# Own places for the transposed cross-attention rows and the rows normalised for them, with new instruction orders

## The chip, the core and the metric

The kernel runs on one core of one Trainium2 chip. The metric is the device time of one execution in microseconds (us), the slowest core's, here the only one. Engines are named as in the profile: PE (TensorE, matrix products), DVE (VectorE), ACT (ScalarE), POOL (GpSimd), SP (SyncE, which issues every DMA here).

## What is computed

A four-stage layer over x, 4 batches of 512 rows of 512, with a context `ctx` of 512 rows of 256 for each batch. `LN` is a layer norm, `rms` a root-mean-square norm.

```python
u, B, C, delta = conv/silu/projections of ctx        # 512 channels, 16 states
state = state * exp(delta * A) + delta * u * B       # a scan along the 512 rows
x = x + ((state summed with C) + D * u) * silu(LN(x) transposed)
h = LN(x) + rms(LN(x)) @ wv @ wo                     # behind a router: only where it fires
x = x + where(routed, h + ffn(rms(h)), LN(x))        # hidden width 1408
x = x + LN(x) @ softmax(q @ k.T).T                   # q, k from ctx
x = x + ternary_ffn(LN(x))                           # hidden width 1365, weights in {-1, 0, 1}
```

## The kernel before, in words

**Tiling.** There are 8 blocks `s` of 256 rows, two for each batch. A block goes through four stages: the scan (16 states, each in two halves of two channel groups), the routed FFN ("F", 11 chunks of 128 hidden columns), the cross-attention, and the ternary FFN ("L", 11 chunks). Block s+1's scan runs beside block s's FFNs. Behind the last scan there is nothing left to run beside them.

**Order of the work.** Each engine runs a list written out in full (the table `ORDER`), in that sequence and no other. A word names a step, its number and its block: `S3.1/5` is the second half of state 3 of block 5. An engine waits at a word until the semaphores that the step needs have come, and everything behind it in the list waits too. The words that matter here, with their lines:

- `exp` (ACT, line 789) makes one half's decay factors; `bc` (PE 559, ACT 797) broadcasts a state's B and C; `dbu` and `add` (POOL 1273, 1280) make the scan's input and add its result to `acc`; `S` (DVE 947 and 952) is the scan of one half: two scans and a product. `exp` waits for the `S` before it in the same half.
- `sp` (ACT 770 to 774, DVE 995 to 1003) makes delta; `acc` and `zroot` (ACT 803, 807) start the sum and serve the gate.
- `head` (DVE 1038) forms the scan stage's result as soon as `add15` is done; `y` transposes it (PE 564) and adds it to x (DVE 1044); `hA`, `hR`, `hB`, `hN` normalise it: moments on DVE, a square root on ACT (696), the inverse on DVE, the scaling on ACT (701).
- `a` (PE 520, ACT 837) transposes those rows into `tT`; `at` (PE 583, DVE 1076) multiplies them by wv·wo and writes the result to `dbuf`; `score` (PE 574, DVE 1067) is the router; `hm`, `hmA`, `hmR`, `hmB` make the rms norm, and `h` (PE 520, ACT 840, DVE 1108) transposes it into two 16-bit halves `hh`, `hl`, which lie in `tT`.
- `Fg`, `Fu` (PE 639 to 641), `Ft` (ACT 861), `Fv` (DVE 1114 and 1118), `Fh` (ACT 867), `Fl` (POOL 1286), `Fd` (PE 663 to 665) are one F chunk; `Lg` to `Ld` (PE 644, 645, 668, 670) one L chunk. `ffend`, `l1end` (DVE 1126, 1152) add the result to x.
- `cA`, `cR`, `cB`, `cN` normalise for the cross-attention into `dbuf`; `c` (PE 520, ACT 837) transposes into `cT`, which is `tT`; `xa` (PE 601, DVE 1147) multiplies by the attention matrix `attnT`. `dA` to `dN` and `d` (PE 520, ACT 842, DVE 1108) do the same for the L stage, through `dbuf` into `dh`, `dl`. `e` and `t` make the attention matrix, once for two blocks.

- `cvt` (ACT 882, DVE 1249) splits the F weights into 16-bit halves, `tern` (DVE 1194, 1196) makes the ternary weights from pieces that SP loads one by one, each after the piece before the last is done. SP's `x1load/1` waits until the last `cvt` is done, as the last weight block lies where it writes.

**Shared places.** One buffer, `dbuf`, holds the `at` result of block s+1 and the rows of `cN` and `dN` of block s, and one, `tT`, holds `a`, `c` and `h`. So DVE at `at` waits until PE has done the second `d` of the block before:

```python
elif kind == "at":
    round_done(dve, kind, n, s)
    if s:
        round_done(dve, "d", 1, s - 1)
```

and in PE's list the two `a` of block s+1 stand behind the two `xa` of block s, which read `tT`. The other parts of the same buffer `arena` belong to the FFNs: `dh`, `dl` at columns 1024 to 2047, `tb` at 2048 to 2559, `pb` at 2560 to 3327.

**Tables.** ACT's `Exp` and `Tanh` run from one table, `Sqrt` and `Ln` from one each; `ACT_TABLE_LOAD` changes it and stands in the profile under the line of the function that needs it.

Of the kernel before, what the change touches and what calls it, by code (L numbers as in the profile page):

```python
# [7 lines left out]
ACT = mybir.ActivationFunctionType  # L8
# [6 lines left out]
P = 128  # L15
# [4 lines left out]
T = 256  # L20
# [24 lines left out]
        xp0/0 xp1/0 bdt/0 dl0/0 dl1/0 bc0/0 bc1/0 bc2/0 xp0/1 xp1/1 bc3/0 bdt/1 bc4/0 ws0/0 dl0/1 ws1/0 wvo0/0 dl1/1 wvo1/0  # L45
        bc5/0 wvo2/0 bc6/0 q/1 wvo3/0 k/1 wvo4/0 bc7/0 bc8/0 bc9/0 bc10/0 tmean/0 bc11/0 bc12/0 bc13/0 bc14/0 bc15/0 bc0/1
        bc1/1 e0/1 e1/1 t0/1 e2/1 t1/1 e3/1 bc2/1 y0/0 t2/1 y1/0 xp0/2 t3/1 xp1/2 a0/0 a1/0 at0/0 score/0 at1/0 bdt/2 dl0/2
        dl1/2 bc3/1 h0/0 h1/0 bc4/1 Fg0/0 Fu0/0 Fg1/0 bc5/1 Fu1/0 Fg2/0 Fu2/0 Fd0/0 Fg3/0 Fd1/0 Fu3/0 Fd2/0 Fg4/0 bc6/1
        Fu4/0 bc7/1 Fg5/0 Fd3/0 Fu5/0 bc8/1 Fg6/0 Fd4/0 Fu6/0 bc9/1 Fg7/0 Fd5/0 Fu7/0 Fg8/0 bc10/1 Fu8/0 Fd6/0 Fg9/0 bc11/1
        Fu9/0 Fd7/0 Fg10/0 Fu10/0 Fd8/0 bc12/1 Fd9/0 Fd10/0 bc13/1 bc14/1 c0/0 bc15/1 c1/0 xa0/0 bc0/2 xa1/0 bc1/2 bc2/2  # L50
        y0/1 y1/1 xp0/3 d0/0 xp1/3 d1/0 bc3/2 a0/1 Lg0/0 a1/1 Lu0/0 at0/1 score/1 at1/1 Lg1/0 Ld0/0 Lu1/0 bc4/2 Lg2/0 bdt/3
        Lu2/0 dl0/3 Lg3/0 Lu3/0 Ld1/0 Lg4/0 Ld2/0 Lu4/0 dl1/3 bc5/2 h0/1 h1/1 Lg5/0 Lu5/0 Lg6/0 Lu6/0 Ld3/0 Ld4/0 Lg7/0
        Lu7/0 Ld5/0 q/3 Lg8/0 k/3 Lu8/0 Ld6/0 Lg9/0 Ld7/0 Lu9/0 bc6/2 Lg10/0 bc7/2 Lu10/0 Ld8/0 Fg0/1 Fu0/1 Ld9/0 Fg1/1
        bc8/2 Fu1/1 Ld10/0 Fg2/1 bc9/2 Fu2/1 Fd0/1 Fg3/1 Fd1/1 Fu3/1 Fd2/1 Fg4/1 bc10/2 Fu4/1 Fg5/1 Fd3/1 Fu5/1 bc11/2 Fg6/1
        bc12/2 Fu6/1 Fd4/1 Fg7/1 Fd5/1 Fu7/1 Fd6/1 Fg8/1 bc13/2 Fu8/1 bc14/2 Fg9/1 Fd7/1 Fu9/1 Fd8/1 Fg10/1 bc15/2 Fu10/1
        Fd9/1 bc0/3 Fd10/1 bc1/3 e0/3 e1/3 c0/1 c1/1 bc2/3 xa0/1 xa1/1 y0/2 y1/2 t0/3 e2/3 t1/3 d0/1 a0/2 d1/1 e3/3 a1/2
        Lg0/1 Lu0/1 at0/2 t2/3 Lg1/1 t3/3 at1/2 score/2 Lu1/1 Ld0/1 Lg2/1 xp0/4 Lu2/1 Ld1/1 Lg3/1 xp1/4 Lu3/1 bc3/3 h0/2
        Lg4/1 Lu4/1 Ld2/1 h1/2 bc4/3 Lg5/1 Lu5/1 bdt/4 Lg6/1 Ld3/1 Lu6/1 Ld4/1 Lg7/1 Ld5/1 Lu7/1 dl0/4 Lg8/1 Ld6/1 Lu8/1
        Ld7/1 Lg9/1 dl1/4 Lu9/1 bc5/3 Lg10/1 bc6/3 Lu10/1 Ld8/1 Fg0/2 Fu0/2 Ld9/1 bc7/3 Fg1/2 Fu1/2 Ld10/1 Fg2/2 Fd0/2 Fu2/2
        Fd1/2 Fg3/2 bc8/3 Fu3/2 Fd2/2 Fg4/2 bc9/3 Fu4/2 Fg5/2 Fd3/2 Fu5/2 bc10/3 Fg6/2 Fu6/2 Fd4/2 Fg7/2 Fd5/2 Fu7/2 bc11/3  # L60
        Fg8/2 Fd6/2 Fu8/2 Fd7/2 Fg9/2 bc12/3 Fu9/2 bc13/3 Fg10/2 Fd8/2 Fu10/2 bc14/3 Fd9/2 bc15/3 Fd10/2 bc0/4 bc1/4 c0/2
        c1/2 bc2/4 xa0/2 y0/3 xa1/2 y1/3 xp0/5 bc3/4 xp1/5 bc4/4 d0/2 d1/2 Lg0/2 a0/3 Lu0/2 a1/3 Lg1/2 Lu1/2 at0/3 score/3
        Lg2/2 at1/3 Lu2/2 Ld0/2 Lg3/2 Ld1/2 Lu3/2 bc5/4 Lg4/2 Lu4/2 Ld2/2 Lg5/2 Lu5/2 bdt/5 h0/3 Lg6/2 Ld3/2 Lu6/2 Ld4/2
        Lg7/2 h1/3 Lu7/2 Ld5/2 Lg8/2 Ld6/2 Lu8/2 Ld7/2 Lg9/2 dl0/5 Lu9/2 dl1/5 Lg10/2 Ld8/2 Lu10/2 bc6/4 Fg0/3 bc7/4 Fu0/3
        Ld9/2 bc8/4 Fg1/3 Fu1/3 Ld10/2 q/5 Fg2/3 Fd0/3 Fu2/3 k/5 Fg3/3 Fd1/3 Fu3/3 Fd2/3 Fg4/3 bc9/4 Fu4/3 Fd3/3 Fg5/3
        bc10/4 Fu5/3 bc11/4 Fg6/3 Fd4/3 Fu6/3 bc12/4 Fg7/3 Fu7/3 Fd5/3 Fg8/3 Fd6/3 Fu8/3 bc13/4 Fg9/3 Fd7/3 Fu9/3 Fd8/3
        Fg10/3 bc14/4 Fu10/3 bc15/4 Fd9/3 Fd10/3 bc0/5 bc1/5 e0/5 e1/5 c0/3 c1/3 xa0/3 bc2/5 xa1/3 y0/4 y1/4 t0/5 e2/5 t1/5
        d0/3 a0/4 d1/3 a1/4 e3/5 at0/4 Lg0/3 Lu0/3 at1/4 score/4 t2/5 Lg1/3 t3/5 Lu1/3 Ld0/3 Lg2/3 xp0/6 Lu2/3 xp1/6 h0/4
        Lg3/3 Ld1/3 Lu3/3 h1/4 Lg4/3 Ld2/3 Lu4/3 bc3/5 Lg5/3 Ld3/3 Lu5/3 bc4/5 bc5/5 Lg6/3 Ld4/3 Lu6/3 Ld5/3 Lg7/3 bdt/6
        Lu7/3 Ld6/3 Lg8/3 dl0/6 Lu8/3 dl1/6 Lg9/3 Ld7/3 Lu9/3 bc6/5 Lg10/3 Ld8/3 Lu10/3 bc7/5 bc8/5 Fg0/4 Fu0/4 Ld9/3 Fg1/4  # L70
        Fu1/4 Ld10/3 Fg2/4 bc9/5 Fu2/4 Fg3/4 Fd0/4 Fu3/4 Fd1/4 Fg4/4 Fd2/4 Fu4/4 Fd3/4 Fg5/4 bc10/5 Fu5/4 Fd4/4 Fg6/4 bc11/5
        Fu6/4 bc12/5 Fg7/4 Fd5/4 Fu7/4 bc13/5 Fg8/4 Fu8/4 Fd6/4 Fg9/4 Fd7/4 Fu9/4 bc14/5 Fg10/4 Fd8/4 Fu10/4 Fd9/4 bc15/5
        bc0/6 Fd10/4 bc1/6 bc2/6 y0/5 c0/4 c1/4 y1/5 xa0/4 xp0/7 xa1/4 xp1/7 bc3/6 bc4/6 a0/5 a1/5 score/5 d0/4 d1/4 at0/5
# [185 lines left out]
def xattn_ffn_kernel(nc, x, ctxT, inprojT, xprojT, dtT, small, wvT, wo, wg, wu, wd, wqT, wkT, w1T, w3T, w2T, out):  # L259
    with ExitStack() as stack:  # L260
# [100 lines left out]
        def parts_of(m, b):  # L361
# [88 lines left out]
        def down_banks(x, s):  # L450
            return DA if (x, s) == SPARE else D
# [877 lines left out]
```

## Time and profile before

| | us |
|---|---|
| median of 3 runs (lowest, highest) | 1415.77 (1414.74, 1415.89) |
| the profiled execution's own time | 1410.48 |
| its span, first to last instruction | 1408.70 |
| end of the last scan in it | 1246.42 |

The profiled execution is 5.29 us shorter than the median, and 1.78 us of it lie outside the span. A row of a timeline gives the start from the span's first instruction, the duration, the engine, the line, output<-inputs, how many were merged, and in brackets the idle time ahead of it and what ended it.

### The profile page before, as it was taken

Reading aid. Unit: us, or ns where it says so; the run is one execution under the profiler, and the core shown is the slowest. Engines: PE = TensorE matmul, PEld = TensorE weight load, DVE = VectorE, ACT = ScalarE, POOL = GpSimd, SP = SyncE. Lnnn points to the kernel's source line nnn. Section 1 sums busy time; section 2 is a strip of 40 time slices with the busy share of each in tenths; the row PEclk is TensorE's granted clock in tenths of the full one; section 3 lists DMA queues with packets and bytes.
Section 4 is the critical chain, followed back from the end, with each engine's and each line's share of the span. In section 5 each row is a group of like instructions: output and inputs, shape, how many; then the busy total and the mean of one; then the engine's idle time right before and its main releaser. Section 6 shows DMA issues by size and latency. Waiting matters only on the chain. (4 is left out here: it accounts for less than half of the span.)

```text
span 1408.7 us, 17591 instructions
## 1 busy us (share of the span) xinstructions
PE 1008.9 (72%) x5789; PEld 665.6 (47%) x5789; DVE 1170.5 (83%) x1975; ACT 809.9 (57%) x1712; POOL 760.7 (54%) x451
## 2 busy tenths in 40 slices
PE   3264014576688957985799759894899669967998
PEld 2121002354356724663466436572567337735665
DVE  3989999999999987899998996899989969964143
ACT  5469435545666655746666665655676666533252
POOL 0246651269646953489446942697449827940112
PEclk7566555689799988998899869897899889989999
DMA  9114222200000000000001000000001000000000
GB/s 367 66 60 149 58 60 77 65 1 1 30 1 16 31 0 1 1 31 1 30 1 46 1 1 0 2 31 30 1 1 31 1 1 1 31 1 0 1 1 31
DMA packets 20415, 44.31 MB, mean 31 GB/s; under 512 B 2090, under 2 KB 3626, under 8 KB 20324
## 3 DMA queue, kind: packets, MB, share of 16 engines
q1 hardware_dynamic: 20324, 43.18, 9.3%
q8 instruction: 47, 0.77, 0.2%
q14 instruction: 44, 0.36, 0.1%
HBM read 38.98 MB, written 4.19 MB: 31 GB/s over the span
## 5 line engine op out<-in xcount | busy, mean ns | idle before, releaser
L1280 POOL TENSOR_TENSOR acc<-acc,dBu 128x1024 f32<-128x1024 f32 x128 | 312.4, 2441 | 198.1 <-DVE dBu L952 191.5
L1273 POOL TENSOR_TENSOR dBu<-du,bcs 128x1024 f32<-128x1024 f32 x128 | 310.9, 2431 | 129.3 <-DVE du L1009 47.4
L789 ACT ACTIVATE DA<-delta,negA 128x256 f32<-128x256 f32 x512 | 223.2, 468 | 122.2 <-DVE dBu L952 117.6
L1286 POOL TENSOR_TENSOR arena<-arena 128x256 f16<-128x256 f32 (+1 forms) x176 | 126.5, 719 | 244.0 <-ACT arena L867 243.5
L952 DVE TENSOR_TENSOR dBu<-DA,bcs 128x512 f32<-128x512 f32 x256 | 177.1, 692 | 26.7
L947 DVE TENSOR_TENSOR_SCAN DA<-DA,carry,dBu 128x256 f32<-128x256 f32 x256 | 178.1, 741 | 0.8 <-POOL dBu L1273 0.6
L947 DVE TENSOR_TENSOR_SCAN DA<-DA,dBu 128x256 f32<-128x256 f32 x256 | 162.7, 681 | 5.1 <-ACT DA L789 4.3
L1114 DVE SCALAR_TENSOR_TENSOR arena<-arena,GU 128x256 f32<-128x256 f32 (+1 forms) x176 | 72.7, 413 | 69.7 <-ACT arena L861 69.2
L639 PE MATMUL GU<-tT,wg_sb 128*128 128x256 f16 x352 | 97.8, 278 | 12.9 <-DVE arena L1118 6.8
L867 ACT ACTIVATE arena<-arena 128x256 f16<-128x256 f32 (+1 forms) x176 | 71.6, 407 | 54.1 <-DVE arena L1118 53.7
L644 PE MATMUL GU<-arena,w1q 128*128 128x256 f16 (+1 forms) x352 | 86.2, 283 | 19.4 <-DVE arena L1118 16.8
L641 PE MATMUL GU<-tT,wg_sb 128*128 128x256 f16 x352 | 98.1, 279 | 0.0
L640 PE MATMUL GU<-tT,wg_sb 128*128 128x256 f16 x352 | 97.9, 278 | 0.0
L639 PE MATMUL GU<-tT,wu_sb 128*128 128x256 f16 x352 | 96.5, 274 | 0.0
L640 PE MATMUL GU<-tT,wu_sb 128*128 128x256 f16 x352 | 96.3, 274 | 0.0
L641 PE MATMUL GU<-tT,wu_sb 128*128 128x256 f16 x352 | 96.2, 273 | 0.0
L559 PE MATMUL M<-low_rows,sel 96*128 96x256 bf16 x256 | 52.3, 295 | 60.1 <-ACT bcs L797 43.8
L520 PE MATMUL M<-ident,arena 128*128 128x128 f32 x128 | 30.5, 400 | 81.2 <-ACT arena L701 54.8
L645 PE MATMUL GU<-arena,w1q 128*128 128x256 f16 (+1 forms) x352 | 86.2, 283 | 0.0
L644 PE MATMUL GU<-arena,w3q 128*128 128x256 f16 (+1 forms) x352 | 84.7, 280 | 0.0
L645 PE MATMUL GU<-arena,w3q 128*128 128x256 f16 (+1 forms) x352 | 84.1, 278 | 0.0
L797 ACT ACTIVATE bcs<-M 128x512 f32<-128x512 f32 x128 | 74.4, 585 | 16.0 <-PE M L559 15.5
(230 smaller groups left out, 2508.1 us busy)
## 6 DMA issues: line engine op xcount, KB each, us to landing
zst<-in_x SPq DMA_DIRECT2D x4, 1024.0 KB, 5.2
x<-in_x SPq DMA_DIRECT2D x8, 512.0 KB, 3.6
out_dram<-x SPq DMA_DIRECT2D x8, 512.0 KB, 2.8
wd_sb<-in_wd SPq DMA_DIRECT2D x1, 2560.0 KB, 24.5
arena<-in_w2T SPq DMA_DIRECT2D x10, 256.0 KB, 2.6
wg_sb<-in_wg SPq DMA_DIRECT2D x1, 2112.0 KB, 11.3
wu_sb<-in_wu SPq DMA_DIRECT2D x1, 2112.0 KB, 17.0
ctx_sb<-in_ctxT SPq DMA_DIRECT2D x4, 512.0 KB, 4.1
```

The source lines that it names most:

```text
L639: nc.tensor.matmul(GU[c % 2][:, cols], hi, hh[:, d, :], start=(d == 0), stop=False)
L640: nc.tensor.matmul(GU[c % 2][:, cols], hi, hl[:, d, :], start=False, stop=False)
L641: last = nc.tensor.matmul(GU[c % 2][:, cols], lo, hh[:, d, :], start=False, stop=(d == KD - 1))
L644: nc.tensor.matmul(GU[c % 2][0:m, cols], w, dh[:, d, :], start=(d == 0), stop=False)
L645: last = nc.tensor.matmul(GU[c % 2][0:m, cols], w, dl[:, d, :], start=False, stop=(d == KD - 1))
L789: last = nc.scalar.activation(dA[j][:, i, :], delta[s % 2][:, e, :], ACT.Exp, scale=negA[:, e * DS + n:e * DS + n + 1])
L797: nc.scalar.activation(bcs[k % 3][:, :, :], M2, ACT.Copy).then_inc(misc_free[bank], 1)
L947: nc.vector.tensor_tensor_scan(dA[j][:, i, :], dA[j][:, i, :], dBu[k % 3][:, e, :], initial, ALU.mult, ALU.add).then_inc(scan_done, 1)
L952: nc.vector.tensor_tensor(dBu[k % 3][:, 2 * j:2 * j + 2, :], dA[j], c_row, ALU.mult)\
L1273: nc.gpsimd.tensor_tensor(dBu[k % 3][:, :, :], du[:, :, :], b_row, ALU.mult).then_inc(dbu_ready, 1)
L1280: nc.gpsimd.tensor_tensor(acc[:, :, :], acc[:, :, :], dBu[k % 3][:, :, :], ALU.add)\
L1286: nc.gpsimd.tensor_tensor(pl[c % 3][0:m, :], pb[c % 3][0:m, :], ph[c % 3][0:m, :], ALU.subtract)\
```

## The change

The change gives two things places of their own in `arena`. The transposed cross-attention rows `cT` move to columns 1024 to 2047 (where `dh` and `dl` come later), and the rows that `cN` and `dN` write move to `cd_rows` at columns 2048 to 3071 (in `tb` and `pb`). The last blocks, whose FFNs interleave, keep the old places. `at` loses its wait for `d`; the first `c` gains a wait for the end of the ternary conversion, which uses those columns. The five lists are replaced by others that hold the same 3,224 words, each engine the same set in another sequence.

```diff
+        cT = arena[:, 1024:2048].rearrange("p (c n) -> p c n", c=KD)
+        cd_rows = arena[:, 2048:3072].rearrange("p (t n) -> p t n", t=NT)
-        cT, u2, qk = tT, xin[:, :, 0:T], tmp1
+        u2, qk = xin[:, :, 0:T], tmp1
+        def rows_of(kind, s):
+            return cd_rows if s < NBLK - (1 if kind[0] == "c" else 2) else dbuf
+
+        def cT_of(s):
+            return cT if s < NBLK - 1 else tT
                     elif kind == "c":
                         pe.wait_ge(c_ready, s + 1)
-                        transposes(M2, dbuf, n)
+                        transposes(M2, rows_of(kind, s), n)
                     elif kind == "d":
                         pe.wait_ge(d_ready, s + 1)
-                        transposes(M2, dbuf, n)
+                        transposes(M2, rows_of(kind, s), n)
-                            last = nc.tensor.matmul(M[:, :], cT[:, c, n * P:(n + 1) * P], attnT[:, c, :],
+                            last = nc.tensor.matmul(M[:, :], cT_of(s)[:, c, n * P:(n + 1) * P], attnT[:, c, :],
-                        normalise("c", s, x1[half], dbuf, c_ready)
+                        normalise("c", s, x1[half], rows_of(kind, s), c_ready)
-                        normalise("d", s, x1[half], dbuf, d_ready)
+                        normalise("d", s, x1[half], rows_of(kind, s), d_ready)
                     elif kind in ("a", "c"):
-                        nc.scalar.activation((cT if kind == "c" else tT)[:, 2 * n:2 * n + 2, :], M2, ACT.Copy)\
+                        if (kind, s) == ("c", 0):
+                            act.wait_ge(tern_done, len(PIECES))
+                        nc.scalar.activation((cT_of(s) if kind == "c" else tT)[:, 2 * n:2 * n + 2, :], M2, ACT.Copy)\
                     elif kind == "at":
                         round_done(dve, kind, n, s)
-                        if s:
-                            round_done(dve, "d", 1, s - 1)
```

Of the lists, the lines that the text speaks of. On DVE, the new list around `cvt18` and `tern0`, then the boundaries of blocks 1 and 2, 3 and 4, and 5 and 6, and the end of the scans:

```diff
+        S7.0/0 cvt13/0 S7.1/0 cvt14/0 S8.0/0 cvt15/0 sp1/1 cvt16/0 cvt17/0 sp2/1 tmean/0 tmean2/0 S8.1/0 cvt18/0 S9.0/0
+        S9.1/0 tern0/0 S10.0/0 tern1/0 S10.1/0 tern2/0 S11.0/0 tern3/0 S11.1/0 tern4/0 S12.0/0 tern5/0 S12.1/0 tern6/0
...
-        S1.1/3 S2.0/3 d1/1 e3/3 S2.1/3 gate/3 t3/3 Lv0/1 at0/2 at1/2 score/2 hm1/2 Lv1/1 hmA/2 conv0/4 hmB/2 Lv2/1 conv1/4
+        S2.1/3 edge/4 S3.0/3 d0/1 at0/2 t2/3 S3.1/3 score/2 at1/2 hm1/2 d1/1 hmA/2 e3/3 hmB/2 gate/3 Lv0/1 h0/2 t3/3 Lv1/1
...
-        edge/6 hA/4 dB/3 e2/5 hB/4 S1.1/5 S2.0/5 t2/5 d0/3 S2.1/5 d1/3 e3/5 at0/4 gate/5 t3/5 Lv0/3 at1/4 score/4 hm1/4
+        S15.0/4 Fv9/3 S15.1/4 e0/5 Fv10/3 S0.0/5 t0/5 S0.1/5 e1/5 t1/5 head/4 ffend/3 y0/4 cA/3 y1/4 cB/3 hA/4 S1.0/5 hB/4
+        S1.1/5 S2.0/5 xa0/3 S2.1/5 S3.0/5 xa1/3 S3.1/5 S4.0/5 dA/3 at0/4 dB/3 S4.1/5 edge/6 at1/4 score/4 hm1/4 d0/3 hmA/4
...
-        S0.0/7 xa0/5 y0/6 S0.1/7 S1.0/7 xa1/5 y1/6 dA/5 hA/6 dB/5 e2/7 hB/6 S1.1/7 S2.0/7 t2/7 d0/5 S2.1/7 d1/5 e3/7 at0/6
-        gate/7 t3/7 Lv0/5 at1/6 score/6 hm1/6 hmA/6 Lv1/5 hmB/6 Lv2/5 S3.0/7 h0/6 Lv3/5 h1/6 Lv4/5 S3.1/7 Lv5/5 S4.0/7 Lv6/5
+        S1.1/7 ffend/5 cA/5 hB/6 cB/5 t0/7 S2.0/7 S2.1/7 S3.0/7 xa0/5 S3.1/7 S4.0/7 at0/6 S4.1/7 xa1/5 dA/5 score/6 t1/7
+        at1/6 dB/5 hm1/6 hmA/6 d0/5 d1/5 hmB/6 e2/7 S5.0/7 h0/6 Lv0/5 S5.1/7 h1/6 e3/7 Lv1/5 t2/7 gate/7 t3/7 Lv2/5 Lv3/5
...
-        Fv9/6 S14.0/7 Fv10/6 S14.1/7 S15.0/7 S15.1/7 ffend/6 cA/6 head/7 cB/6 y0/7 y1/7 hA/7 hB/7 xa0/6 xa1/6 dA/6 dB/6
-        score/7 d0/6 d1/6 at0/7 at1/7 hm1/7 Lv0/6 hmA/7 Lv1/6 Lv2/6 hmB/7 h0/7 h1/7 Fv0/7 Fv1/7 Fv2/7 Fv3/7 Fv4/7 Fv5/7
+        S15.0/7 S15.1/7 Fv7/6 head/7 Fv8/6 Fv9/6 y0/7 y1/7 hA/7 Fv10/6 hB/7 ffend/6 cA/6 cB/6 at0/7 score/7 at1/7 hm1/7
+        hmA/7 hmB/7 xa0/6 xa1/6 h0/7 h1/7 dA/6 dB/6 Fv0/7 Fv1/7 d0/6 Fv2/7 Fv3/7 Fv4/7 Fv5/7 d1/6 Fv6/7 Fv7/7 Fv8/7 Fv9/7
```

On PE, the end; on ACT, the first line, the boundary of blocks 5 and 6, and the new list's `hR/7`; on SP, the second and third lines of the list:

```diff
-        Fd4/6 Fu6/6 bc13/7 Fg7/6 Fu7/6 Fd5/6 Fg8/6 Fd6/6 Fu8/6 Fd7/6 Fg9/6 bc14/7 Fu9/6 bc15/7 Fg10/6 Fd8/6 Fu10/6 Fd9/6
-        Fd10/6 y0/7 y1/7 c0/6 c1/6 xa0/6 xa1/6 a0/7 a1/7 score/7 d0/6 d1/6 at0/7 Lg0/6 at1/7 Lu0/6 Lg1/6 Lu1/6 Lg2/6 Lu2/6
-        Ld0/6 Ld1/6 Ld2/6 h0/7 h1/7 Fg0/7 Fu0/7 Fg1/7 Fu1/7 Fg2/7 Fd0/7 Fu2/7 Fd1/7 Fg3/7 Fd2/7 Fu3/7 Fg4/7 Fu4/7 Fd3/7
+        Fd3/6 bc15/7 Fg6/6 Fu6/6 Fd4/6 Fg7/6 Fu7/6 Fg8/6 Fd5/6 Fu8/6 Fd6/6 Fg9/6 Fu9/6 y0/7 y1/7 Fg10/6 Fd7/6 Fu10/6 Fd8/6
+        Fd9/6 Fd10/6 a0/7 a1/7 at0/7 score/7 c0/6 at1/7 c1/6 xa0/6 xa1/6 h0/7 h1/7 Fg0/7 Fu0/7 Fg1/7 d0/6 Fu1/7 d1/6 Fg2/7
...
-        xp0/0 conv0/0 xp1/0 conv1/0 u/0 acc0/0 bdt/0 zroot/0 bdt2/0 dl0/0 dl1/0 bc0/0 sp/0 bc1/0 bc2/0 z/0 exp0.0/0 exp0.1/0
+        xp0/0 conv0/0 xp1/0 conv1/0 u/0 bdt/0 bdt2/0 acc0/0 dl0/0 zroot/0 bc0/0 dl1/0 sp/0 exp0.0/0 z/0 bc1/0 xp0/1 bc2/0
...
-        e1/7 cN/5 exp0.1/7 c0/5 bc2/7 c1/5 acc0/7 exp1.0/7 exp1.1/7 exp2.0/7 t0/7 t1/7 dR/5 hR/6 dN/5 hN/6 e2/7 exp2.1/7
+        bc4/7 c0/5 c1/5 exp3.0/7 exp3.1/7 exp4.0/7 a1/6 exp4.1/7 dR/5 dN/5 t0/7 bc5/7 d0/5 d1/5 hmR/6 exp5.0/7 exp5.1/7 e2/7
...
+        Ft5/6 exp14.1/7 Fh5/6 bc15/7 exp15.0/7 Ft6/6 Fh6/6 Ft7/6 exp15.1/7 Fh7/6 Ft8/6 Ft9/6 Fh8/6 Fh9/6 Ft10/6 hR/7 Fh10/6
...
-        abs4/0 abs5/0 abs6/0 abs7/0 abs8/0 abs9/0 abs10/0 ctxload/1 abs11/0 abs12/0 abs13/0 abs14/0 abs15/0 abs16/0 abs17/0
-        abs18/0 tern0/0 tern1/0 x1load/1 tern2/0 tern3/0 tern4/0 tern5/0 tern6/0 tern7/0 tern8/0 tern9/0 tern10/0 tern11/0
+        abs4/0 abs5/0 abs6/0 abs7/0 abs8/0 abs9/0 abs10/0 abs11/0 abs12/0 abs13/0 abs14/0 abs15/0 abs16/0 abs17/0 abs18/0
+        x1load/1 tern0/0 tern1/0 ctxload/1 tern2/0 tern3/0 tern4/0 tern5/0 tern6/0 tern7/0 tern8/0 tern9/0 tern10/0 tern11/0
```

## Rows read from the trace of the kernel before

**Rows 1.** The page: busy time of each engine, share of the span, instructions.

```profile
PE 1008.9 (72%) x5789; PEld 665.6 (47%) x5789; DVE 1170.5 (83%) x1975; ACT 809.9 (57%) x1712; POOL 760.7 (54%) x451
```

**Rows 2.** Windows: busy us (count) by engine, PE to POOL; granted clock, DMA share.

```profile
60.00:1246.00 1186.00, 847.77 (x4843) 558.18 (x4843) 1073.44 (x1770) 726.00 (x1555) 724.33 (x402) 0.83 0.08 24
1246.00:1408.70 162.70, 140.85 (x890) 93.74 (x890) 60.85 (x143) 52.81 (x101) 27.08 (x35) 0.94 0.02 7
```

**Rows 3.** Waits of VectorE from 60 to 1246 us: total, times, longest.

```profile
DVE tmp L995 <- ACT lnw L774: 17.6, 5, 4.4
DVE arena L1076 <- PE M L583: 17.6, 8, 4.4
...
DVE x L1147 <- PE M L601: 5.2, 4, 2.0
DVE mask L1067 <- PE M L574: 4.5, 5, 0.9
DVE negmax L1160 <- PE M L615: 4.3, 2, 2.2
```

**Rows 4.** Timeline of VectorE, `at0/6`: start, duration, instruction, [idle before].

```profile
1156.92 0.75 DVE L1076 SCALAR_TENSOR_TENSOR arena<-M,head_rs,bvo 128x512 f32<-128x512 f32 x1 [3.53 <-PE M L583]
```

**Rows 5.** Timeline of VectorE: end of the last scan, and `head/7`.

```profile
1245.73 0.69 DVE L952 TENSOR_TENSOR dBu<-DA,bcs 128x512 f32<-128x512 f32 x1
...
1249.55 1.23 DVE L1038 TENSOR_TENSOR a<-acc,zst 128x1024 f32<-128x1024 f32 x1
```

**Rows 6.** Timeline of VectorE: the last instruction.

```profile
1404.01 1.41 DVE L1152 SCALAR_TENSOR_TENSOR x<-D,fout,x 128x512 f32<-128x512 f32 x2 [2.32 <-PE D L670]
```

**Rows 7.** VectorE groups: busy us, mean ns | idle before, what ended it.

```profile
L952 DVE TENSOR_TENSOR dBu<-DA,bcs 128x512 f32<-128x512 f32 x256 | 177.1, 692 | 26.7
L947 DVE TENSOR_TENSOR_SCAN DA<-DA,dBu 128x256 f32<-128x256 f32 x256 | 162.7, 681 | 5.1 <-ACT DA L789 4.3 <-POOL dBu L1273 0.5
L1118 DVE SCALAR_TENSOR_TENSOR arena<-arena,GU 128x256 f32<-128x256 f32 (+1 forms) x176 | 74.0, 420 | 6.1
```

**Rows 8.** Timeline of ScalarE at the start: `acc0/0`.

```profile
19.81 1.70 ACT L803 ACTIVATE acc<-xin,halfD 128x256 f32<-128x256 f32 x4 [1.29 <-DVE xin L981]
```

**Rows 9.** DMA issues on the page: count, size, median us from issue to landing.

```profile
x<-in_x SPq DMA_DIRECT2D x8, 512.0 KB, 3.6
...
arena<-in_w2T SPq DMA_DIRECT2D x10, 256.0 KB, 2.6
```

**Rows 10.** Groups on ScalarE: table loads, by the line that needs them.

```profile
L696 ACT ACT_TABLE_LOAD x25 | 32.1, 1283 | 0.4
...
L789 ACT ACT_TABLE_LOAD x7 | 9.0, 1283 | 0.1
```

**Rows 11.** Timeline of ScalarE: one change of tables.

```profile
1289.21 1.28 ACT L696 ACT_TABLE_LOAD   x1
1290.51 0.20 ACT L696 ACTIVATE hm_sd<-hm_va 128x2 f32<-128x2 f32 x1
```

**Rows 12.** Timeline of GpSimd: the last `add`.

```profile
1246.50 2.35 POOL L1280 TENSOR_TENSOR acc<-acc,dBu 128x1024 f32<-128x1024 f32 x1 [1.10 <-DVE dBu L952]
```

**Rows 13.** Timeline of ScalarE: `hN/7`.

```profile
1256.75 1.52 ACT L701 ACTIVATE a<-x,head_nshift,head_rs 128x512 f32<-128x512 f32 x2 [0.44 <-DVE head_nshift L917]
```

**Rows 14.** Timeline of TensorE: `xa/6`, `score/7`, `at0/7`, `at1/7`, first of `Fg0/7`.

```profile
1255.61 9.25 PE L601 MATMUL M<-arena,tT 128*128 128x512 f32 x16 [0.84 <-issue]
...
1267.08 1.92 PE L574 MATMUL M<-smalls,tT 128*128 128x1 f32 x16 [0.78 <-ACT tT L837]
...
1271.94 6.19 PE L583 MATMUL M<-wvo,tT 128*128 128x512 f32 x8 [0.56 <-DVE arena L1108]
...
1278.85 3.60 PE L583 MATMUL M<-wvo,tT 128*128 128x512 f32 x8
...
1296.40 0.27 PE L639 MATMUL GU<-tT,wg_sb 128*128 128x256 f16 x1 [1.62 <-DVE tT L1108]
```

**Rows 15.** Window of line 1114 alone over the last FFN: busy, count.

```profile
1374.00:1401.00 27.00, 4.39 (x11) 1.00 0.06 21
```

More of the change, by code:

```diff
@@ L44 @@
     "PE": """
[L45 to L73, printed above, removed]
@@ new lines @@
+        xp0/0 xp1/0 bdt/0 dl0/0 bc0/0 dl1/0 xp0/1 bc1/0 bc2/0 bc3/0 xp1/1 bdt/1 bc4/0 ws0/0 dl0/1 ws1/0 dl1/1 bc5/0 bc6/0
+        wvo0/0 bc7/0 wvo1/0 wvo2/0 bc8/0 bc9/0 bc10/0 wvo3/0 wvo4/0 tmean/0 q/1 bc11/0 bc12/0 k/1 bc13/0 bc14/0 bc15/0 bc0/1
+        bc1/1 e0/1 t0/1 e1/1 e2/1 t1/1 e3/1 bc2/1 t2/1 y0/0 y1/0 xp0/2 t3/1 xp1/2 a0/0 a1/0 at0/0 at1/0 bdt/2 score/0 dl0/2
+        dl1/2 bc3/1 h0/0 h1/0 Fg0/0 bc4/1 Fu0/0 Fg1/0 Fu1/0 Fg2/0 bc5/1 Fu2/0 Fg3/0 Fd0/0 Fu3/0 Fg4/0 Fd1/0 Fu4/0 Fg5/0
+        Fd2/0 bc6/1 Fu5/0 bc7/1 Fg6/0 Fu6/0 Fg7/0 Fu7/0 Fd3/0 Fd4/0 Fg8/0 bc8/1 Fu8/0 bc9/1 Fd5/0 Fg9/0 Fu9/0 Fg10/0 Fd6/0
@@ new lines @@
+        bc10/1 Fu10/0 Fd7/0 bc11/1 Fd8/0 Fd9/0 bc12/1 Fd10/0 bc13/1 bc14/1 c0/0 c1/0 bc15/1 xa0/0 bc0/2 xa1/0 bc1/2 bc2/2
+        y0/1 y1/1 xp0/3 d0/0 xp1/3 d1/0 a0/1 a1/1 bc3/2 Lg0/0 Lu0/0 Lg1/0 Lu1/0 at0/1 score/1 Lg2/0 Lu2/0 at1/1 Lg3/0 Ld0/0
+        Lu3/0 bdt/3 Lg4/0 bc4/2 Lu4/0 Ld1/0 dl0/3 h0/1 Ld2/0 Lg5/0 Lu5/0 Lg6/0 Lu6/0 Ld3/0 h1/1 dl1/3 bc5/2 Lg7/0 Lu7/0
+        Ld4/0 Ld5/0 Ld6/0 Lg8/0 Lu8/0 Lg9/0 bc6/2 Lu9/0 q/3 Lg10/0 Lu10/0 bc7/2 Ld7/0 Fg0/1 Fu0/1 k/3 Fg1/1 Ld8/0 Ld9/0
+        Fu1/1 Ld10/0 bc8/2 Fg2/1 Fu2/1 Fg3/1 Fu3/1 Fd0/1 Fd1/1 Fg4/1 Fu4/1 bc9/2 bc10/2 Fd2/1 Fg5/1 Fu5/1 Fg6/1 Fu6/1 Fg7/1
@@ new lines @@
+        Fg3/2 Fd0/2 Fu3/2 Fd1/2 Fg4/2 Fu4/2 Fd2/2 bc10/3 Fg5/2 bc11/3 Fu5/2 Fg6/2 Fu6/2 Fd3/2 Fg7/2 bc12/3 Fu7/2 Fg8/2
+        bc13/3 Fu8/2 Fd4/2 Fd5/2 Fd6/2 bc14/3 Fg9/2 Fu9/2 Fg10/2 Fd7/2 Fd8/2 Fu10/2 bc15/3 Fd9/2 bc0/4 bc1/4 Fd10/2 bc2/4
+        y0/3 xp0/5 y1/3 xp1/5 c0/2 c1/2 xa0/2 a0/3 a1/3 xa1/2 at0/3 score/3 at1/3 bdt/5 bc3/4 dl0/5 d0/2 d1/2 dl1/5 Lg0/2
+        Lu0/2 h0/3 h1/3 Lg1/2 bc4/4 bc5/4 bc6/4 Lu1/2 Lg2/2 Lu2/2 Lg3/2 Lu3/2 Ld0/2 q/5 Lg4/2 Lu4/2 Ld1/2 k/5 bc7/4 Lg5/2
+        Lu5/2 Ld2/2 Ld3/2 Lg6/2 Lu6/2 Lg7/2 bc8/4 Lu7/2 Ld4/2 Lg8/2 Lu8/2 bc9/4 Lg9/2 Ld5/2 Lu9/2 Ld6/2 Lg10/2 Lu10/2 bc10/4
@@ new lines @@
+        bc8/5 Ld5/3 Lg8/3 Lu8/3 bdt/6 Lg9/3 Lu9/3 Ld6/3 Lg10/3 Lu10/3 dl0/6 dl1/6 Fg0/4 Ld7/3 Ld8/3 Ld9/3 Fu0/4 bc9/5 bc10/5
+        Fg1/4 bc11/5 Fu1/4 Fg2/4 Fu2/4 Ld10/3 Fd0/4 Fg3/4 Fu3/4 Fd1/4 bc12/5 Fg4/4 Fu4/4 Fg5/4 bc13/5 Fu5/4 Fd2/4 Fd3/4
+        Fg6/4 Fu6/4 bc14/5 Fg7/4 Fu7/4 Fg8/4 bc15/5 Fu8/4 Fd4/4 Fd5/4 bc0/6 Fg9/4 Fu9/4 Fd6/4 bc1/6 Fd7/4 Fg10/4 Fu10/4
+        Fd8/4 Fd9/4 bc2/6 Fd10/4 bc3/6 y0/5 y1/5 xp0/7 xp1/7 bc4/6 c0/4 c1/4 xa0/4 a0/5 a1/5 xa1/4 at0/5 score/5 at1/5 bc5/6
+        d0/4 bdt/7 d1/4 Lg0/4 h0/5 h1/5 Lu0/4 dl0/7 dl1/7 Lg1/4 bc6/6 Lu1/4 Lg2/4 Lu2/4 bc7/6 Ld0/4 Lg3/4 bc8/6 Lu3/4 Lg4/4
@@ L228 @@
[L228 to L232 removed]
+        add14/0 dbu1/1 add15/0 dbu2/1 x1a/0 add0/1 dbu3/1 add1/1 dbu4/1 add2/1 Fl0/0 Fl1/0 Fl2/0 Fl3/0 add3/1 dbu5/1 dbu6/1
```

289 lines of the change are left out of this document (147 added, 142 removed).

## The prediction, made before the change was run

> **What bounds the kernel now.** I read the page first. VectorE is busy for 1170.5 us, 83% of the span, TensorE as the next for 72% [rows 1]. Then the windows, cut where the last scan ends: from 60 to 1246 us VectorE is busy for 1073.4 of 1186 us, and over the last 162.7 us for 60.9 [rows 2]. So there are two stages with different bounds. While scans run, time is VectorE's work plus its idle time, some 113 us. Behind them a chain decides, with TensorE at work for 140.9 of 162.7 us.
>
> VectorE's waits up to 1246 us say where the idle time is: 17.6 us before `sp1`, for ScalarE's logarithm; 17.6 before `at`, for its products; 5.2, 4.5 and 4.3 before `xa`, `score` and `e` [rows 3]. What is left of the 113 us is mostly gaps of a tenth of a microsecond. A timeline at a boundary of blocks shows what such a wait is: at `at0/6` VectorE stood still for 3.53 us, released by TensorE's product (line 583), not by a transpose of `d` (line 520) [rows 4]. The last scan ends at 1245.73 + 0.69 = 1246.42 [rows 5], the last addition at 1405.42 [rows 6], so the tail is 159.0 us.
>
> **The change, part by part.** I sum against the profiled execution: 1408.7 of span, 1410.48 in all. It lies 5.29 below the median, so I apply the difference to 1415.77.
>
> *The removed wait* is worth 0 by itself: TensorE's old list has the second `d` ahead of `at` or beside it, and the idle time ends with the product. The two buffers cost no instruction. The new wait of the first `c` costs 0: `tern34/0` stands before `Fv3/0` in VectorE's new list, a whole FFN ahead. All else comes from the orders.
>
> *Work moved behind the last scan.* In the old list all 11 `Fv` of block 6 stand before `S15.1/7`, in the new one seven. Four pairs of 2 x 0.42 us leave the scan stage: -3.3 us [rows 7].
>
> *The start.* The new ScalarE list puts `acc0/0` (1.70 us [rows 8]) between `bdt2` and `dl0`, on the way to `sp/0`, for which VectorE has nothing else to do: +1.7 us, between 0 (if later idle time takes it up) and +3. On SP the load of `tern0` now stands behind `x1load/1`, which waits for the last `cvt`. Two scan halves (each 2 x 0.68 + 0.69 = 2.05 us [rows 7]) cover 4.1 us of it; the two transfers take 3.6 and 2.6 us one behind the other [rows 9], 2.6 if they overlap. So 0 to +2.1; I take +1.
>
> *Tables.* Counted along ScalarE's lists, both change tables 69 times, so the total stays. But 7 loads stood before an `exp` of a scan, which is what the trace has, and 17 do in the new list; most of the other 10 stood before a tanh of an FFN chunk. A load takes 1.28 us [rows 10], and the function starts 1.30 us after the load does [rows 11]. From below: with 7 such loads VectorE's waits for `exp` sum to only 4.3 us [rows 7], so perhaps nothing. From above: 10 x 1.28 = +12.8. I take +3, half of 4.3 / 7 for each, as one half's scan usually covers the other's `exp`. The Trainium skill, "ScalarE: Activation LUTs", section "What ACT_TABLE_LOAD costs", gives 1283 ns for the load and about 1380 ns more for a drain at each switch, an estimate of 26.6 us for ten and +23.6 on the sum below; the rows here agree on the load and leave 0.02 us between it and its function.
>
> *The boundaries.* With its own places block s+1 no longer runs behind `xa` and `d`, and the new list sets other scan halves between a step and the answer to it. Between `hB/6` and `at0/6` stood three halves, and the wait was 3.53 us; now there are five, 4.1 us more cover, so that wait should go. Between `at0/6` and `at1/6` there was none, now one. Between `hB/4` and `at0/4` there were three, now six. Against this, between `hB/2` and `at0/2` there were five and now are two, so a wait of up to 6 us arises there. Of the 17.6 I take 4 off, and of the 14.0 us at `xa`, `score` and `e` [rows 3] another 4, as scans stand between these too: -8. It can be the whole 17.6 (-18), or +8 if two of the new places are misjudged as the old one was. `sp1`'s 17.6 us I leave: by the distance between `bdt` and `sp1` block 1 gains, and the other six are about as short as before.
>
> *The tail.* Before, the way from the last scan to the first product of F7 was 1296.40 - 1246.42 = 50.0 us. TensorE went through both `xa/6` (9.25 us) before it could transpose for `at`, as they shared `tT`. After, the way is: the last `add` 2.4 [rows 12]; from `head` (1249.55) to the end of `hN` (1256.75 + 1.52) 8.7 [rows 5, 13], with a change of tables in it 10.0; three `Fv` pairs set in between, of 2.5 us, of which I leave 1.7 (the `y` transposes cover the rest); two `a` with their copies 2.2, which is what lies between the end of `xa` (1264.86) and `score` (1267.08); `at0`, `score`, `at1` and a `c` 3.6 + 1.9 + 3.6 + 0.5; from the end of `at1` (1282.45) to F7 14.0 as before, with `xa/6` hidden in it [rows 14]. That is 39.9, so -10.1. Given back: three chunks of L6 that used to run ahead of F7 now follow it, at 27 / 11 = 2.5 us each [rows 15], 7.5 together, and the two `d/6` inside F7, 1.0. Net -1.6, between -8 (the 2.2 and the 14.0 overlap with F6's last chunks) and +5 (`at0` at 6.2 us, as in the trace, and the table change twice).
>
> Sum: -3.3 + 1.7 + 1 + 3 - 8 - 1.6 = -7.2. That is 1401.5 of span, or 1408.6 us as a median.
>
> **The rivals.** A change under 0.2% (2.8 us) is about what a measurement of this kernel can't tell from none.
>
> *The cover works everywhere.* The `at` waits go altogether (-17.6), the tables cost nothing, the tail gets its -8: -3.3 + 1.7 + 1 - 17.6 - 8 = -26.2, or 1389.6. For it speaks that two boundaries have twice the scans. Against it speaks `at0/2`, whose cover was cut.
>
> *The tables decide, and it gets slower.* The scans that now fill the boundaries are those whose `exp` stands right behind a root's table (as `exp5.0/7` behind `hmR/6`). If VectorE reaches them sooner than ScalarE, each of ten loads costs its 1.28 us, and the cover earns nothing: -3.3 + 1.7 + 1 + 12.8 + 0 - 1.6 = +10.6, or 1426.4. It decides from 0.22 us a load, where the sum without the cover, -2.2 before the loads, is zero. For it: 17 loads against 7. Against it: 4.3 us of waits for 7 loads. With the figure of the Trainium skill's page for a switch, an estimate, this rival would be worse by 13.8 us.
>
> *Nothing comes of it.* The change frees two places, but the wait it removes was never the late one [rows 4]. If the new waits are as large as the old ones, as one list misjudges about what the other does, -8 becomes 0 or +3 and the sum -2 to +4: about 1416.
>
> **How the numbers follow.** The forecast, 1408.6, holds 0.43, with a range of its own from 1400 to 1412.9 (0.2% below the median). The cover that works everywhere holds 0.17, the tables 0.22, nothing 0.18. Faster is the first two, 0.60; same 0.18; slower 0.22. The range reaches to 1390 below, all but the rival's last part, and to 1427 above.
>
> **What would show it.** Of the steps: the last scan should end near 1241 us and F7 begin some 40 us later; `at` waits should fall from 17.6 to about 14 us, with one at `at0/2`; the wait of `sp1` stays near 17 us; 17 table loads stand at the line of the scans' `exp`, and VectorE's waits there come to between 4 and 10 us. The forecast is wrong if the scans' waits for ScalarE pass 12 us, if VectorE's busy time itself moves by more than 5 us (the same instructions, but I have no row for how their durations answer to another neighbourhood), or if F7 begins as late after the last scan as before.

## The result and the profile after

The changed kernel takes 1379.18 us (median of four runs, 1378.96 to 1381.77) against 1415.83 us: the ratio is 0.9746, 95% interval 0.9731 to 0.9762. It is faster by 2.5%, as forecast in direction, and by 29 us more than forecast. The profiled execution took 1379.10 us with a span of 1377.0. Line numbers have moved by 8 to 10: the scan's lines 947 and 952 are now 957 and 962, `head` 1048, `at` 1084, `sp` 1005 to 1013, `exp` 797, `dbu` 1281, `add` 1288.

The page's busy times, to be held against [rows 1]:

```profile
PE 1002.6 (73%) x5789; PEld 668.8 (49%) x5789; DVE 1106.8 (80%) x1975; ACT 796.0 (58%) x1712; POOL 749.1 (54%) x451
```

The same 1975 instructions kept VectorE busy for 1106.8 us instead of 1170.5. This is the first thing to see, for the prediction had no term for it. The windows, cut at the new end of the last scan (columns as in [rows 2]), say where:

```profile
60.00:1223.00 1163.00, 835.20 (x4755) 552.94 (x4756) 1008.79 (x1764) 712.87 (x1553) 707.05 (x397) 0.84 0.08 24
1223.00:1377.00 154.00, 144.16 (x981) 100.39 (x978) 64.25 (x152) 53.14 (x107) 30.33 (x40) 0.99 0.02 8
```

1073.4 us in the scan stage became 1008.8, of which the four `Fv` pairs account for 3.4. The last scan ends at 1223.95 instead of 1246.42 (-22.5), and from there to the end of the span are 153.1 us instead of 162.3 (-9.2). Together that is the 31.7 us by which the spans differ.

VectorE's waits in the scan stage did not fall, they rose (total, times, longest; the largest old ones are [rows 3]):

```profile
DVE arena L1122 <- ACT arena L871: 27.8, 22, 3.5
DVE DA L957 <- POOL dBu L1281: 16.3, 12, 5.7
DVE arena L1084 <- PE M L591: 9.7, 6, 4.6
DVE DA L957 <- ACT DA L797: 8.9, 8, 2.3
DVE tmp L1005 <- ACT lnw L782: 7.2, 5, 2.9
...
DVE x L1155 <- PE M L609: 4.4, 5, 1.3
```

Three more rows of this view, from the kernel before:

```profile
DVE arena L1114 <- ACT arena L861: 7.7, 12, 1.5
...
DVE DA L947 <- ACT DA L789: 4.3, 4, 2.2
...
DVE DA L947 <- POOL dBu L1273: 0.6, 2, 0.5
```

The waits before `at` and `sp1` are smaller, but those before the FFN chunks grew from 7.7 to 27.8 us, and before the scans those for GpSimd's `dbu` from 0.6 to 16.3 and for ScalarE's `exp` from 4.3 to 8.9. So the gain must lie in the durations. Groups of VectorE by line and shape, before (busy us, mean ns | idle):

```profile
L1166 DVE TENSOR_SCALAR delta<-delta,prec 128x512 f32<-128x512 f32 x16 | 18.6, 1164 | 0.6
L1003 DVE SCALAR_TENSOR_TENSOR delta<-delta,lnw 128x1024 f32<-128x1024 f32 x8 | 18.2, 2273 | 0.3
L1038 DVE TENSOR_TENSOR a<-acc,zst 128x1024 f32<-128x1024 f32 x8 | 17.3, 2169 | 0.0
```

and after:

```profile
L962 DVE TENSOR_TENSOR dBu<-DA,bcs 128x512 f32<-128x512 f32 x256 | 177.2, 692 | 27.4 <-DVE DA L957 0.9
...
L1013 DVE SCALAR_TENSOR_TENSOR delta<-delta,lnw 128x1024 f32<-128x1024 f32 x8 | 10.8, 1356 | 0.3
L1048 DVE TENSOR_TENSOR a<-acc,zst 128x1024 f32<-128x1024 f32 x8 | 10.4, 1296 | 1.7 <-POOL acc L1288 1.7
L1174 DVE TENSOR_SCALAR delta<-delta,prec 128x512 f32<-128x512 f32 x16 | 8.9, 554 | 0.6
```

`head` (line 1038, now 1048) fell from a mean of 2169 ns to 1296. The product of the scans (line 962), with one operand in PSUM, kept its 692 ns. A timeline of VectorE and GpSimd shows what lengthens `head`. Before, at the end of block 2's scans:

```profile
512.60 2.34 POOL L1280 TENSOR_TENSOR acc<-acc,dBu 128x1024 f32<-128x1024 f32 x1 [3.27 <-DVE dBu L952]
512.62 2.60 DVE L1166 TENSOR_SCALAR delta<-delta,prec 128x512 f32<-128x512 f32 x1
515.11 2.34 POOL L1273 TENSOR_TENSOR dBu<-du,bcs 128x1024 f32<-128x1024 f32 x1 [0.17 <-POOL acc L1280]
515.15 3.38 DVE L1038 TENSOR_TENSOR a<-acc,zst 128x1024 f32<-128x1024 f32 x1
```

and after, at the same `head/2`:

```profile
523.85 2.35 POOL L1281 TENSOR_TENSOR dBu<-du,bcs 128x1024 f32<-128x1024 f32 x1 [0.17 <-POOL acc L1288]
...
525.91 1.38 DVE L1048 TENSOR_TENSOR a<-acc,zst 128x1024 f32<-128x1024 f32 x1
```

In the first, `t1/3` started 0.02 us after GpSimd's `add` and ended 0.28 us after it; its shortest duration is 0.48. `head/2` started 0.04 us after `dbu` and ended 1.08 us after it; elsewhere `head` takes 1.23 [rows 5]. Read so, each stood still until GpSimd's instruction was done, and the profile counts that as busy time of VectorE (the meeting is tried by itself below). In the second, `dbu` had 0.29 us left, and `head/2` took 1.38.

I summed this over all of VectorE's records: what an instruction took above the shortest of its line and shape, where that is over 0.15 us ("lengthened"), and its pauses of over 0.25 us ("waits"), by block, from the end of one block's scans to the next:

| block | before: us | lengthened | waits | after: us | lengthened | waits |
|---|---|---|---|---|---|---|
| 0 (and the start) | 222.7 | 29.3 | 32.2 | 218.4 | 23.3 | 34.5 |
| 1 | 148.3 | 13.6 | 2.5 | 148.9 | 9.2 | 6.7 |
| 2 | 141.6 | 14.4 | 3.0 | 152.1 | 3.7 | 25.0 |
| 3 | 155.8 | 13.9 | 15.6 | 150.7 | 2.2 | 25.2 |
| 4 | 149.2 | 18.2 | 7.3 | 139.9 | 7.4 | 11.0 |
| 5 | 155.2 | 16.5 | 14.4 | 149.9 | 7.2 | 14.6 |
| 6 | 146.9 | 15.8 | 7.3 | 136.6 | 8.0 | 8.4 |
| 7 | 126.8 | 5.2 | 12.3 | 127.4 | 0.6 | 11.2 |
| sum | 1246.4 | 126.9 | 94.6 | 1223.9 | 61.6 | 136.6 |

Lengthening fell by 65.3 us and waits rose by 42.0. That makes -23.3 us, against the 22.5 by which the last scan ends earlier; the `Fv` pairs and the smaller gaps are the rest. From 60 us on, 87 of the 89 lengthened instructions of before, and all 51 of after, started while GpSimd was at work. The scans, their product and the chunks' two steps, with an operand in PSUM, started in such a stretch 727 times of 1051 in the kernel before, and none of them is among the 89.

The tail. TensorE after (start, duration; the old rows are [rows 14]):

```profile
1237.68 1.04 PE L528 MATMUL M<-ident,a 128*128 128x128 f32 x8
1239.54 3.67 PE L591 MATMUL M<-wvo,tT 128*128 128x512 f32 x8 [0.83 <-ACT tT L847]
...
1245.23 3.68 PE L591 MATMUL M<-wvo,tT 128*128 128x512 f32 x8
...
1250.18 7.11 PE L609 MATMUL M<-arena 128*128 128x512 f32 x16 [0.84 <-ACT arena L847]
...
1260.19 0.27 PE L647 MATMUL GU<-tT,wg_sb 128*128 128x256 f16 x1 [1.46 <-issue]
```

F7 begins 1260.19 - 1223.95 = 36.2 us behind the last scan instead of 50.0: the two `xa/6` now lie behind `at1/7`, where they fill the time that VectorE and ScalarE need for the norm. From F7's first product to the end are 116.8 us instead of 112.3. That is -13.8 + 4.5, the -9.3 of the tail.

### The profile page after: what moved, and what is told of

It reads as the page before. It is cut to its first block and busy times, and to the rows that moved or that the text cites. A ratio compares the mean times of both kernels' runs of the same rounds, so it can differ in the third digit from the quotient of the medians.

```text
span 1377.0 us, 17578 instructions
## 1 busy us (share of the span) xinstructions
PE 1002.6 (73%) x5789; PEld 668.8 (49%) x5789; DVE 1106.8 (80%) x1975; ACT 796.0 (58%) x1712; POOL 749.1 (54%) x451
## 5 line engine op out<-in xcount | busy, mean ns | idle before, releaser
L1288 POOL TENSOR_TENSOR acc<-acc,dBu 128x1024 f32<-128x1024 f32 x128 | 307.6, 2403 | 177.8 <-DVE dBu L962 164.7
L1281 POOL TENSOR_TENSOR dBu<-du,bcs 128x1024 f32<-128x1024 f32 x128 | 307.3, 2404 | 156.7 <-DVE du L1019 55.2
L1294 POOL TENSOR_TENSOR arena<-arena 128x256 f16<-128x256 f32 (+1 forms) x176 | 122.4, 701 | 252.7 <-ACT arena L877 252.4
L957 DVE TENSOR_TENSOR_SCAN DA<-DA,carry,dBu 128x256 f32<-128x256 f32 x256 | 178.3, 742 | 14.3 <-POOL dBu L1281 10.5
L652 PE MATMUL GU<-arena,w1q 128*128 128x256 f16 (+1 forms) x352 | 88.7, 288 | 21.6 <-DVE arena L1126 17.5
L653 PE MATMUL GU<-arena,w1q 128*128 128x256 f16 (+1 forms) x352 | 88.2, 287 | 0.0
L652 PE MATMUL GU<-arena,w3q 128*128 128x256 f16 (+1 forms) x352 | 88.0, 287 | 0.0
L653 PE MATMUL GU<-arena,w3q 128*128 128x256 f16 (+1 forms) x352 | 87.8, 286 | 0.0
L871 ACT ACTIVATE arena<-GU,ghalf 128x256 f32<-128x256 f32 x88 | 41.1, 467 | 77.1 <-PE GU L649 77.1
```

Source lines behind the costliest of these rows:

```text
L652: nc.tensor.matmul(GU[c % 2][0:m, cols], w, dh[:, d, :], start=(d == 0), stop=False)
L653: last = nc.tensor.matmul(GU[c % 2][0:m, cols], w, dl[:, d, :], start=False, stop=(d == KD - 1))
L957: nc.vector.tensor_tensor_scan(dA[j][:, i, :], dA[j][:, i, :], dBu[k % 3][:, e, :], initial, ALU.mult, ALU.add).then_inc(scan_done, 1)
L1281: nc.gpsimd.tensor_tensor(dBu[k % 3][:, :, :], du[:, :, :], b_row, ALU.mult).then_inc(dbu_ready, 1)
L1288: nc.gpsimd.tensor_tensor(acc[:, :, :], acc[:, :, :], dBu[k % 3][:, :, :], ALU.add)\
L1294: nc.gpsimd.tensor_tensor(pl[c % 3][0:m, :], pb[c % 3][0:m, :], ph[c % 3][0:m, :], ALU.subtract)\
```

## The experiments

Call it a meeting when a VectorE instruction starts while a GpSimd one runs. Two theories for the scan stage, from the traces: **ports** (the new orders bring VectorE less often into GpSimd's way, -65 us, of which waits take 42 back) and **lag** (four chunks of F6, work of all engines, are handed over the last scan, and that shortens the stage). A third, **places**, says that what helps is that the two things no longer share a buffer. GpSimd's and VectorE's operations are the same everywhere unless a diff says otherwise, and the lines of lists taken out are those of the kernel after.

### The new places with the old lists

All five lists are those of the kernel before; of VectorE's, the line at the last scan, against the kernel after:

```diff
-        S15.0/7 S15.1/7 Fv7/6 head/7 Fv8/6 Fv9/6 y0/7 y1/7 hA/7 Fv10/6 hB/7 ffend/6 cA/6 cB/6 at0/7 score/7 at1/7 hm1/7
+        S11.1/7 Fv7/6 S12.0/7 S12.1/7 Fv8/6 S13.0/7 S13.1/7 Fv9/6 S14.0/7 Fv10/6 S14.1/7 S15.0/7 S15.1/7 ffend/6 cA/6 head/7
```

> The new places with the old five lists. Ports (the gain of the scan stage comes from fewer VectorE instructions that are lengthened beside a GpSimd one, an effect of the orders): 1414 to 1418 us, with VectorE's lengthened instructions at 115 to 130 us as before. Places (what helps is that rows and transposes no longer share a buffer): TensorE may write products for `at` earlier, and the waits of `at` fall from 17.6 to under 8 us: 1400 to 1408 us. My prediction, by which the buffers alone are worth nothing, gives 1416.

Measured: 1415.82 us, ratio to the kernel before 0.9999 (0.9989 to 1.0008). Lengthened are 120.7 us from 60 us on, and the waits of `at` stay at 17.6 us. The places alone are worth nothing, so "places" falls. The profiled execution of this run, at 1415.41 us, lies near the median, while that of the kernel before ran 5.3 us under its own. Its last scan ends at 1250.7 us and 162.7 remain, so against it the change saves 26.8 us in the scan stage and 9.6 in the tail, where the two profiles compared above give 22.5 and 9.2. The reverse, the new lists on the old places, was not tried: they read and write buffers that would not be free.

### Old lists with the new tail, with and without the four chunks

VectorE's list around the last scan; the first kernel:

```diff
-        S15.0/7 S15.1/7 Fv7/6 head/7 Fv8/6 Fv9/6 y0/7 y1/7 hA/7 Fv10/6 hB/7 ffend/6 cA/6 cB/6 at0/7 score/7 at1/7 hm1/7
+        S11.1/7 Fv7/6 S12.0/7 S12.1/7 Fv8/6 S13.0/7 S13.1/7 Fv9/6 S14.0/7 Fv10/6 S14.1/7 S15.0/7 S15.1/7 head/7 y0/7 y1/7 hA/7
```

> The new places, the old lists up to the last scan and the new ones behind it. If stage and tail add up, the last scan ends within 3 us of 1246 and the tail is about 9 us shorter than the old one, less what F6's four chunks no longer give (they are done before the last scan here): 1402 to 1408 us. If the tail gains only because of the four chunks of F6 that the new lists set into it, 1412 to 1418 us. My prediction gave the tail 1.6 us: 1414.

Measured: 1405.41 us, ratio 0.9923 (0.9905 to 0.9942). The last scan ends at 1248.2, the rest takes 153.4 us: stage and tail add up, and the new tail is worth 9 us by itself. F7 begins 36.5 us behind the last scan, without any chunk of F6 in that stretch. The second kernel defers the chunks:

```diff
+        S11.1/7 S12.0/7 S12.1/7 S13.0/7 S13.1/7 S14.0/7 S14.1/7 S15.0/7 S15.1/7 Fv7/6 head/7 Fv8/6 Fv9/6 y0/7 y1/7 hA/7 Fv10/6
```

> As the run with the old lists and the new tail, but the last four chunks of F6 are set behind the last scan, as in the new lists. Lag (handing work of all engines over the last scan is what shortens the scan stage): the last scan ends 15 to 22 us earlier than in the old lists, 1380 to 1392 us in all. Ports: only the chunks' own 3 to 8 us leave the stage, and they come back behind it: 1400 to 1410 us, lengthened instructions still 110 to 130 us.

Measured: 1405.74 us, ratio 0.9923 (0.9901 to 0.9944); last scan at 1247.8, tail 154.8. Handing over the four chunks makes the last scan end 0.4 us earlier and costs the tail 1.4. "Lag" falls.

### New lists with the old tail

```diff
-        S15.0/7 S15.1/7 Fv7/6 head/7 Fv8/6 Fv9/6 y0/7 y1/7 hA/7 Fv10/6 hB/7 ffend/6 cA/6 cB/6 at0/7 score/7 at1/7 hm1/7
+        Fv5/6 S14.0/7 S14.1/7 Fv6/6 S15.0/7 S15.1/7 Fv7/6 Fv8/6 Fv9/6 Fv10/6 ffend/6 cA/6 head/7 cB/6 y0/7 y1/7 hA/7 hB/7
```

> The new places, the new lists up to the last scan, then the old order of the tail (behind what is left of F6). Ports: the last scan ends within 3 us of 1224, VectorE's lengthened instructions sum to 55 to 65 us, and the time is 1386 to 1396 us. If the gain of the scan stage came out of the way in which the tail is drawn up, it is 1405 to 1416.

Measured: 1404.28 us, ratio 0.9920 (0.9899 to 0.9940). The stage did as expected: last scan at 1225.8, lengthened 61.1 us. The total missed its range by 8 us and lies just under that of the other case, but not by its mechanism. I had not counted that in this order all four chunks stand ahead of `head/7`: F7 begins 63.8 us behind the last scan, and the tail takes 176.2.

### Old lists in the first half, new ones in the second

> The new places; old lists to the end of block 3's scans, new ones from there. By block, old and new lists reach the end of block 3's scans at 668.3 and 670.1 us, so all the gain of the scan stage lies behind: if blocks add up, the last scan ends at 1220 to 1227 us and the run takes 1374 to 1383 us, like the kernel after. If the gain needs the new start, 1390 to 1405.

```diff
+        S15.1/3 head/3 y0/3 S0.0/4 y1/3 hA/3 edge/5 zn/4 hB/3 conv0/5 zn2/4 S0.1/4 S1.0/4 xa0/2 conv1/5 gate/4 S1.1/4 S2.0/4
```

(The line of VectorE's list at the seam.) Measured: 1377.04 us, ratio 0.9718 (0.9699 to 0.9736), the last scan at 1222.9. Blocks add up: all of the gain in the scan stage comes from the lists of blocks 4 to 6, as the table of blocks says. In this run 93.6 us are lengthened, 32 more than in the kernel after, and its scans end as early: what the new lists take off the lengthening in blocks 0 to 3 is paid back whole, in waits.

### GpSimd's steps on a quarter of the columns

The input and the sum of the other three channel groups are left out. With the kernel before and, in the same way, with the kernel after:

```diff
-                        nc.gpsimd.tensor_tensor(dBu[k % 3][:, :, :], du[:, :, :], b_row, ALU.mult).then_inc(dbu_ready, 1)
+                        nc.gpsimd.tensor_tensor(dBu[k % 3][:, 0:1, :], du[:, 0:1, :], b_row, ALU.mult).then_inc(dbu_ready, 1)
...
-                        nc.gpsimd.tensor_tensor(acc[:, :, :], acc[:, :, :], dBu[k % 3][:, :, :], ALU.add)\
+                        nc.gpsimd.tensor_tensor(acc[:, 0:1, :], acc[:, 0:1, :], dBu[k % 3][:, 0:1, :], ALU.add)\
```

> The kernel before with `dbu` and `add` on one of the four channel groups only (the scan's input and the sum of the other three groups are left out), old orders. Ports: with GpSimd at work for a quarter of the time VectorE's lengthened instructions fall from 123 to under 40 us, and the run is 1310 to 1350 us. Without such an effect VectorE's busy time stays at 1170 us and the run within 10 us of 1416, as the scans hardly wait for GpSimd (0.5 us).

> The kernel after with `dbu` and `add` on one of the four groups only, new orders. Ports: lengthened instructions under 25 us, the waits for GpSimd's `dbu` (16 us) gone too, 1310 to 1335 us; against the run with old orders and the same short steps the difference shrinks from 36 us to 5 to 20 us, most of it the tail. If the orders gain by something other than VectorE's meetings with GpSimd, the difference stays at 30 to 40 us.

Measured: 1350.73 us with the old lists (ratio 0.9541, 0.9522 to 0.9560), 1348.27 with the new (0.9517, 0.9497 to 0.9537). Lengthened are 24.2 and 14.8 us, as expected of "ports"; the times lie above my ranges, by 1 and 13 us. Waits came up where the lengthening was (144.5 us with the old lists, 94.6 in the kernel before), and with the new lists those for `dbu` fell from 16.3 to 4.4 us but did not go. Windows from 60 us to the last scan, first of the old lists:

```profile
60.00:1192.00 1132.00, 840.30 (x4843) 557.10 (x4843) 971.75 (x1771) 722.60 (x1555) 312.41 (x402) 0.84 0.08 25
```

then of the new:

```profile
60.00:1193.00 1133.00, 836.72 (x4760) 557.09 (x4761) 961.52 (x1765) 710.74 (x1549) 297.95 (x397) 0.85 0.08 25
```

Without touching one VectorE instruction, its busy time in this stage fell from 1073.4 to 971.8 us with the old lists. And old and new lists now end their scans at the same time, 1192.0 and 1193.3 us, where with full steps they were 22.5 us apart. The profiled spans still differ by 5.6 us, which is the tails' difference (159.8 and 152.9) less 1.4 us of the stage; the medians differ by 2.5, less than the 5 to 20 expected. These two runs decide: the new orders' gain in the scan stage exists only while GpSimd's steps are long.

### GpSimd's steps in two halves

The same arithmetic in twice as many instructions, in the kernel before and in the same way in the kernel after:

```diff
-                        nc.gpsimd.tensor_tensor(dBu[k % 3][:, :, :], du[:, :, :], b_row, ALU.mult).then_inc(dbu_ready, 1)
+                        for c in (0, 2):
+                            last = nc.gpsimd.tensor_tensor(dBu[k % 3][:, c:c + 2, :], du[:, c:c + 2, :], b_row, ALU.mult)
+                        last.then_inc(dbu_ready, 1)
```

> The kernel before with GpSimd's two steps for a state (`dbu` and `add`) each issued as two instructions over half the columns, the same arithmetic. Ports: a VectorE instruction that meets a GpSimd one is held until that one ends, so halving the pieces about halves what is lost: VectorE's lengthened instructions fall from 123 to 55 to 85 us, its waits stay, 1375 to 1400 us. If the lengthening has another cause, their sum stays above 110 us and the time is 1412 to 1422 (GpSimd pays something for each further instruction).

> The kernel after with the same halves on GpSimd. Ports: lengthened instructions fall from 59 to 25 to 42 us, 1355 to 1375 us. With another cause: above 52 us, 1377 to 1386 us.

Measured: 1403.84 us in the kernel before (ratio 0.9912, 0.9895 to 0.9928), with 80.7 us lengthened instead of 122.9. That is inside the 55 to 85 expected, but the time is 4 us above its range, for the waits, expected to stay, rose (those of `at` from 17.6 to 22.8 us). In the kernel after it got worse, 1391.70 us (0.9822, 0.9804 to 0.9840), and the expectation failed: a lengthened instruction lost 0.74 us instead of 1.16, but there were 78 of them instead of 51, 57.5 us in all. That sum is what I had put down for another cause (above 52 us); the smaller loss of each is what speaks for "ports", and the sum by itself does not. Halves cost GpSimd more, too. Its groups in the second kernel, where the whole step took 2404 ns:

```profile
L1282 POOL TENSOR_TENSOR dBu<-du,bcs 128x512 f32<-128x512 f32 x256 | 332.2, 1322 | 149.4 <-DVE du L1019 54.0 <-issue 48.7 <-ACT bcs L805 42.1
```

Two halves take 2.64 us, and VectorE's waits for `dbu` grew from 16.3 to 21.8 us.

### The meeting by itself

Behind the end of the kernel after, eight kinds of VectorE instruction, each three times with GpSimd idle and three times started while it adds over 128x1024:

```diff
+                    lambda: nc.vector.tensor_tensor(a[:, 0, :], du2, x1[0][:, 0, :], ALU.mult),
+                    lambda: nc.vector.tensor_tensor(a[:, 0, 0:8], x1[0][:, 0, 0:8], x1[0][:, 1, 0:8], ALU.mult),
+                    lambda: nc.vector.tensor_tensor(a[:, 0, :], DA[0][:, :], x1[0][:, 0, :], ALU.mult),
...
+                            if beside:
+                                step(nc.vector.memset(thr[:, 0:1], 0.0))
+                                nc.vector.memset(thr[:, 1:2], 0.0).then_inc(bench_go, 1)
...
+                    nc.gpsimd.tensor_tensor(acc[:, :, :], lnw[:, :, :], dBu[0][:, :, :], ALU.add).then_inc(bench_done, 1)
```

> The kernel after, with a row of single VectorE instructions behind its end (another 60 to 150 us in all), each three times with GpSimd idle and three times started while GpSimd runs an addition over 128x1024. Ports: an instruction with two operands in SBUF starts its work when GpSimd ends, whatever its size: a product over 128x512 goes from 0.69 us to about 2.3, one over 128x8 from under 0.2 to about 1.7 to 2.3; the product with one operand in PSUM keeps its 0.69 us; bn_stats keeps its time; a scaling by a constant of one operand (tensor_scalar) keeps its time if it is the two operands that matter, and is lengthened if any SBUF access is held. Sharing of bandwidth instead of waiting: the lengthening grows with the instruction's size and the small ones keep their time.

The timeline; of four kinds one alone and one beside GpSimd (both operands in SBUF, 128x512; the same, 128x8; one operand in PSUM, of which only the one beside GpSimd is shown; a scaling, one operand):

```profile
1379.58 0.68 DVE L1262 TENSOR_TENSOR a<-du,x 128x512 f32<-128x512 f32 x1
...
1383.69 2.34 POOL L1329 TENSOR_TENSOR acc<-lnw,dBu 128x1024 f32<-128x1024 f32 x1 [0.85 <-DVE thr L1279]
1384.16 2.42 DVE L1262 TENSOR_TENSOR a<-du,x 128x512 f32<-128x512 f32 x1
...
1390.49 0.15 DVE L1263 TENSOR_TENSOR a<-x 128x8 f32<-128x8 f32 x1
...
1395.14 2.34 POOL L1329 TENSOR_TENSOR acc<-lnw,dBu 128x1024 f32<-128x1024 f32 x1 [0.33 <-DVE thr L1279]
1395.61 1.90 DVE L1263 TENSOR_TENSOR a<-x 128x8 f32<-128x8 f32 x1
...
1407.01 2.35 POOL L1329 TENSOR_TENSOR acc<-lnw,dBu 128x1024 f32<-128x1024 f32 x1 [0.23 <-DVE thr L1279]
1407.43 0.68 DVE L1264 TENSOR_TENSOR a<-DA,x 128x512 f32<-128x512 f32 x1
...
1413.63 0.42 DVE L1265 TENSOR_SCALAR a<-x 128x512 f32<-128x512 f32 x1
...
1418.73 2.15 DVE L1265 TENSOR_SCALAR a<-x 128x512 f32<-128x512 f32 x1
```

All three of each agree within 0.06 us. The product over 128x512 goes from 0.68 to 2.42 us, ending 0.55 us after GpSimd; the one over 128x8 from 0.15 to 1.90, ending 0.03 us after it. So it is a wait until GpSimd's instruction ends, and not a share of a bandwidth: the large and the small one lose the same 1.74 to 1.75 us. The product with an operand in PSUM keeps its 0.68. Line 1267 (bn_stats) and line 1269 (a reciprocal) keep theirs, 0.68 and 0.19, in all three. The scaling of one SBUF operand is held too (0.42 to 2.15, and over 128x8 from 0.16 to 1.90), so two operands are not what decides. Line 1268, a product of two SBUF operands and a constant, is held like the first (0.68 to 2.42).

The Trainium skill, "SBUF — State Buffer", section "Who interferes with whom", says that a VectorE instruction with two SBUF inputs contends with a GpSimd one that reads SBUF, and so does one in a mode that takes both of VectorE's ports; that the lock is exclusive, and whichever issues first blocks the other for its whole length; and it counts `tensor_scalar` among those that can enter such a mode. The rows agree: some 1.75 us are lost whatever the size, by these kinds, and nothing by those with one SBUF operand that are not scalings.

GpSimd is held as well where VectorE came first. In the kernel before:

```profile
910.59 1.57 DVE L1003 SCALAR_TENSOR_TENSOR delta<-delta,lnw 128x1024 f32<-128x1024 f32 x1
...
911.04 3.33 POOL L1273 TENSOR_TENSOR dBu<-du,bcs 128x1024 f32<-128x1024 f32 x1
```

This `dbu` started 0.45 us into VectorE's instruction and took 3.33 us, where 2.34 is the shortest. Counted as for VectorE above, GpSimd's own instructions were lengthened by 29.3 us in the scan stage before, from 60 us on, and by 17.8 after.

### Seven meetings taken out by hand

VectorE's list of block 0, where pieces of the ternary weights stand behind second halves, as `add` starts:

```diff
-        S9.1/0 tern0/0 S10.0/0 tern1/0 S10.1/0 tern2/0 S11.0/0 tern3/0 S11.1/0 tern4/0 S12.0/0 tern5/0 S12.1/0 tern6/0
+        S10.0/0 tern0/0 tern1/0 S10.1/0 S11.0/0 tern2/0 tern3/0 S11.1/0 S12.0/0 tern4/0 tern5/0 S12.1/0 S13.0/0 tern6/0
```

> The kernel after with nothing moved but VectorE's first 13 pieces of the ternary weights, of which seven stand behind the second half of a state, where GpSimd's addition starts, and are held 2.0 us each; here all stand behind a first half. Ports: five to seven of these go, block 0's scans end 8 to 14 us earlier and the run takes 1364 to 1373 us. If what counts is not the meeting with GpSimd, nothing changes: 1377 to 1382 (or slower, if the pairs of pieces wait for their loads).

Measured: 1380.81 us, ratio 0.9759 (0.9737 to 0.9781), no better than the kernel after, and in the range given for "nothing changes". Block 0 was lengthened by 19.8 us instead of 23.3, and waited 41.4 instead of 34.5. The timelines of VectorE (line 1200) and GpSimd:

```profile
158.91 1.27 DVE L953 TENSOR_TENSOR_SCAN DA<-DA,dBu 128x256 f32<-128x256 f32 x2
160.28 0.69 DVE L958 TENSOR_TENSOR dBu<-DA,bcs 128x512 f32<-128x512 f32 x1
160.89 0.82 DVE L1198 TENSOR_SCALAR w1q<-arena,thr 128x512 fp8e4<-128x512 f32 x1
161.74 2.74 DVE L1200 SCALAR_TENSOR_TENSOR w1q<-arena,thr,w1q 128x512 fp8e4<-128x512 f32 x1
...
169.37 1.28 DVE L953 TENSOR_TENSOR_SCAN DA<-DA,dBu 128x256 f32<-128x256 f32 x2 [1.72 <-ACT DA L793]
```

```profile
159.08 2.35 POOL L1284 TENSOR_TENSOR acc<-acc,dBu 128x1024 f32<-128x1024 f32 x1 [0.26 <-DVE dBu L958]
161.59 2.34 POOL L1277 TENSOR_TENSOR dBu<-du,bcs 128x1024 f32<-128x1024 f32 x1 [0.17 <-POOL acc L1284]
```

The piece no longer meets `add`, it meets the `dbu` right behind it (161.59 to 163.93; the piece ends at 164.48). And two halves in a row come too soon for ScalarE's next `exp` (1.72 us). A meeting that is moved is not yet removed, and one that is removed can leave a wait in its place.

### A mixture

Block 2 is the one that the new lists made slower, by 10.5 us: 10.7 us less lengthened, 22.0 us more waits. The new lists with the old ones for block 2 alone:

```diff
-        S15.0/2 cB/1 t1/3 S15.1/2 S0.0/3 S0.1/3 head/2 xa0/1 S1.0/3 S1.1/3 y0/2 xa1/1 y1/2 S2.0/3 dA/1 hA/2 e2/3 dB/1 hB/2
+        S13.0/2 Fv9/1 S13.1/2 Fv10/1 S14.0/2 S14.1/2 ffend/1 du/3 cA/1 e0/3 S15.0/2 cB/1 e1/3 t0/3 S15.1/2 t1/3 S0.0/3 S0.1/3
```

> The new places and new lists, with the old lists for block 2 alone, which the new ones made 10.6 us slower (7 us fewer lengthened, but 22 us more of waits). If blocks add up: block 2 back at 141 to 144 us and 1366 to 1374 us in all. If what is saved there is only put off to the next block, 1377 to 1382.

Measured: 1367.13 us (1365.95 to 1370.10), ratio to the kernel before 0.9661 (0.9644 to 0.9679). This beats both kernels, the changed one by 12 us. Block 2 takes 138.7 us and the blocks behind it what they took: 13.0 us lengthened, but only 1.9 of waits. Fewer meetings are worth nothing where as much is paid for them in waits.

## Why the prediction was wrong

**The step that failed** is one that the sum does not show: that 1073.4 us of VectorE's work move through the change untouched, but for the -3.3 of F6. The text named it as a condition ("if VectorE's busy time itself moves by more than 5 us") and said that it had no row for it. It had: `head/7` stands in [rows 5] with 1.23 us, and a group of the same trace gives `head` a mean of 2169 ns. Some 43% of that group was time spent behind GpSimd. The term, put at nothing, measured -65 us of lengthening, of which waits took 42 back. That the direction came out as forecast is in part luck: the waits as a whole rose, and only a term that the sum did not have brings the scan stage under its old time.

**The boundaries, -8.** Single places came as argued: `at0/6` fell from 3.53 to 0.34 us, `at0/4` from 4.45 to none, and `at0/2` rose to 4.59. The waits that the term was made of, those of `at`, `xa`, `score` and `e`, fell from 31.6 to 16.9 us, by 14.7, more than forecast and inside its bounds. What was wrong is that all others stay: waits of all kinds rose by 42 us, most at places that the prediction did not look at, the FFN chunks (7.7 to 27.8 us) and GpSimd's `dbu` (0.6 to 16.3). That an engine which is no longer held up comes sooner to what it waits for fits the run with short GpSimd steps, where waits rose with the old lists, too (94.6 to 144.5 us). `sp1`, taken as unchanged, fell from 17.6 to 7.2.

**The tail, -1.6.** The mechanism was right: `xa/6` leaves the way to F7, which begins after 36.2 us (forecast 39.9, before 50.0). The payment was mis-sized: 4.5 us came back instead of 8.5, so that the tail's -9.2 lies outside the term's own bounds of -8 to +5. The run with the old lists and the new tail measured the tail's gain alone, 9 us.

**The small terms.** F6's four chunks left the stage as forecast, but brought nothing of their own (0.4 us). The start was not 1.7 us later: the first scan begins at 50.74 us instead of 51.24. `tern0` waited 0.31 us where +1 was taken. Tables: 17 loads stand at the line of `exp`, as counted, and VectorE's waits for `exp` came to 8.9 us, inside the 4 to 10 forecast.

```profile
L797 ACT ACT_TABLE_LOAD x17 | 21.8, 1283 | 0.3
```

Of the rivals, "the cover works everywhere" came nearest, at 1389.6, but mostly for a reason that it did not contain (the `at` waits, which it took off whole, fell by 7.9 of 17.6 us); "nothing comes of it" was right of the places alone. What stays open is why the new lists lose less to meetings in every block. The runs show that they do, and that in blocks 4 to 6 this is what pays; they show no simple rule by which an order avoids meetings.

## What to carry to other kernels

A busy engine need not be working: before taking its busy time as fixed, compare each group's mean with its shortest instruction, and lay the timeline of VectorE beside that of GpSimd wherever they differ. Where both run elementwise work on SBUF, an order is judged by what meets what, and a VectorE product or scaling with all its operands in SBUF is best placed where GpSimd rests; a product can instead be given an operand in PSUM. Count the waits that come in return before believing the gain. Judge lists block by block: parts of two orders can be joined, and the joined one was 12 us better than the better of the two.

## What the runs showed of the hardware

- A VectorE instruction over 128x8 of SBUF, 0.15 us alone, takes 1.90 us if it starts 0.47 us into a GpSimd instruction of 2.34 us; one of 128x512 with an operand in PSUM takes 0.68 in both cases. The profile shows the first as busy, not as waiting.
- A GpSimd `dbu` takes, on average, 2.40 us for 128x1024 (the kernel after), 1.32 for 128x512 (its halves) and 0.78 for 128x256 (quarters, old lists). The three lie on a line, by which each instruction costs 0.24 us whatever its size.
- TensorE's granted clock over the 50 us behind the last scan was 0.78 and 0.87 in two windows before, between its levels of 1.2 and 2.4 GHz, where it was busy for 16.3 of 24 and 20.1 of 26 us. After, with F6's last chunks in that stretch, it was busy for 14.6 of 16 and 17.5 of 20 us at 1.00, the upper level. The clock is not what shortened that way: with the old lists and the new tail the clock there was 0.76, and F7 began after 36.5 us just the same. Before:

```profile
1246.00:1270.00 24.00, 16.31 (x58) 9.77 (x59) 12.68 (x34) 7.56 (x13) 4.68 (x2) 0.78 0.00 1
1270.00:1296.00 26.00, 20.07 (x92) 11.41 (x90) 12.06 (x25) 8.01 (x14) 2.34 (x3) 0.87 0.00 1
```

  and after:

```profile
1224.00:1240.00 16.00, 14.62 (x99) 9.68 (x97) 10.55 (x25) 6.96 (x13) 7.34 (x6) 1.00 0.01 2
1240.00:1260.00 20.00, 17.54 (x64) 9.24 (x62) 11.52 (x28) 4.31 (x8) 0.00 (x0) 1.00 0.00 0
```
